# B and C of a Mamba-2 layer from one accumulation group of 128 rows and one tanh

**Trace summary.** One profiled execution on the slowest core, in us unless ns is written; L12 is line 12 of the kernel. 1 busy time (PEld: TensorE's weight loads), 2 busy tenths in 40 slices (PEclk: granted clock), 3 DMA queues, 4 the chain that ended last, 5 costly groups with the idle time before them and its releaser, 6 DMA issues.

```text
span 1699.3 us, 46101 instructions
## 1 busy us (share of the span) xinstructions
PE 1416.2 (83%) x14831; PEld 1206.2 (71%) x14832; DVE 1058.6 (62%) x2840; ACT 846.2 (50%) x1480; POOL 704.2 (41%) x993
## 2 busy tenths in 40 slices
PE   4882478788888888888752599999999999999996
PEld 3782256566666666666641398988889898988996
DVE  3563468888888888888858544444444444444443
ACT  1211356766666666666641255444544454445443
POOL 1000245565666666666543333333333333333331
PEclk9896688999999999999965599999999999999998
DMA  9983123221111111111220011111111111111110
GB/s 224 306 214 109 38 57 101 83 92 46 49 57 56 57 51 57 51 57 51 76 89 14 19 37 42 36 42 39 40 37 42 38 39 38 41 40 41 38 41 12
DMA packets 76564, 110.39 MB, mean 65 GB/s; under 512 B 8785, under 2 KB 62494, under 8 KB 76375
## 3 DMA queue, kind: packets, MB, share of 16 engines
q1 hardware_dynamic: 61256, 72.92, 14.7%
q0 software_dynamic: 12304, 34.28, 6.8%
q10 hardware_dynamic: 2944, 2.42, 0.6%
HBM read 80.56 MB, written 36.16 MB: 69 GB/s over the span
## 4 chain that ended last, share of the span: by engine, by line
PE 60%; DVE 12%; ACT 8%; issue 8%; POOL 1%; DMA 0%; DVEq 0%; ACTq 0%; POOLq 0%
PE ps L1563 20%; PE ps L1422 7%; PE ps L1583 7%; PE ps L1584 6%; PE ps L1585 6%; PE ps L1444 5%; PE ps L1586 2%; DVE arena L486 2%; DVE arena L1090 2%; PE ps L1572 2%; PE ps L1426 2%; DVE arena L1075 1%; DVE arena L1074 1%; ACT arena L804 1%; PE ps L1503 1%
## 5 line engine op out<-in xcount | busy, mean ns | idle before, releaser
L904 ACT ACTIVATE arena<-ps,inv_h 128x768 f32<-128x768 f32 x194 | 172.8, 891 | 372.4 <-PE ps L1563 372.4
L1563 PE MATMUL ps<-arena,w_all 128*128 128x128 f16 (+1 forms) x5820 | 349.3, 220 | 3.2 <-ACT arena L904 2.7
L1563 PEld LDWEIGHTS ps<-arena,w_all 128*128 128x128 f16 (+3 forms) x5820 | 332.2, 98 | 13.1 <-issue 2.8
L1583 PE MATMUL ps<-w_all,arena 128*128 128x192 f16 (+1 forms) x1164 | 287.8, 247 | 2.9 <-DVE arena L1346 2.9
L1585 PE MATMUL ps<-w_all,arena 128*128 128x192 f16 (+1 forms) x1164 | 286.9, 247 | 0.0
L1584 PE MATMUL ps<-w_all,arena 128*128 128x192 f16 (+1 forms) x1164 | 286.9, 247 | 0.0
L729 POOL DMA_INDIRECT out_dram<-arena x97 | 102.5, 1056 | 401.3 <-DVE arena L1341 386.3
L1339 DVE SCALAR_TENSOR_TENSOR arena<-ps,arena 128x192 f32<-128x192 f32 x97 | 40.5, 418 | 276.7 <-PE ps L1586 276.7
L1346 DVE SCALAR_TENSOR_TENSOR arena<-arena,g_scale 128x768 f16<-128x768 f32 x194 | 191.6, 1029 | 2.0 <-ACT arena L907 2.0
L907 ACT ACTIVATE arena<-arena,g_scale 128x768 f16<-128x768 f32 x194 | 181.4, 935 | 7.9
L1444 PEld LDWEIGHTS ps<-arena 128*128 128x128 f32 x1080 | 131.9, 195 | 47.3 <-DVE arena L486 27.8
(11 more groups left out here) (263 smaller groups left out, 2990.9 us busy)
## 6 DMA issues: line engine op xcount, KB each, us to landing
ffn_rows<-arena SPq DMA_DIRECT2D x30, 577.5 KB, 3.3
arena<-h_rows SPq DMA_DIRECT2D x60, 288.0 KB, 3.2
arena<-in_L_ffn_W_dram SPq DMA_DIRECT2D x18, 576.0 KB, 6.2
w_all<-in_x_dram SPq DMA_DIRECT2D x16, 588.0 KB
arena<-in_L_ffn_W_dram SPq DMA_DIRECT2D x18, 384.0 KB, 3.6
arena<-in_L_ffn_W_dram SPq DMA_DIRECT2D x36, 192.0 KB, 4.6
h_rows<-in_txt_dram POOLq DMA_DIRECT2D x1, 6144.0 KB, 31.6
h_rows<-w_all SPq DMA_DIRECT2D x16, 147.0 KB
```

The lines of the kernel that those rows point to most:

```text
L904: act.activation(g32[i].rearrange("p (b f) -> p b f", b=2), ps[:, bank:bank + 2, 0:384], ACT.Gelu, scale=inv_h[:, 0:1]).then_inc(gelu_done ...
L1563: last = nc.tensor.matmul(o, lhs, r, start=m == 0, stop=m == 4)
L1583: nc.tensor.matmul(o, hi, wc(W2hi), start=c == 0, stop=False)
```

**Old kernel.**

- time, median of three runs: 1701.81 us (1694.21 to 1702.83)
- span of the profiled execution: 1699.3 us
- TensorE matmul busy: 1416.2 us, 83%
- VectorE busy: 1058.6 us, 62%
- ScalarE busy: 846.2 us, 50%
- GpSimd busy: 704.2 us, 41%
- granted TensorE clock from 280 to 850 us: 0.97
- TensorE, VectorE, ScalarE busy there (570 us): 486.48, 488.82, 383.94 us

**Reference program.**

```python
def step(h, x_t):
    zxbcdt = x_t @ W_in
    z = zxbcdt[:, :D_INNER]                             # 384
    xBC = zxbcdt[:, D_INNER:D_INNER + CONV_CH]          # 384 + 2 * 64
    dt = zxbcdt[:, D_INNER + CONV_CH:]                  # 6 heads
    xBC = jax.nn.silu(xBC * w_last + conv_b)
    x = xBC[:, :D_INNER].reshape(B, NHEADS, HEADDIM)
    Bm = xBC[:, D_INNER:D_INNER + D_STATE]
    Cm = xBC[:, D_INNER + D_STATE:]
    dt = jax.nn.softplus(dt + dt_bias)
    dA = jnp.exp(dt * A)
    h = h * dA[:, :, None, None] + (dt[:, :, None] * x)[..., None] * Bm[:, None, None, :]
    y = jnp.einsum('bhpn,bn->bhp', h, Cm) + D[None, :, None] * x
    y = y.reshape(B, D_INNER) * jax.nn.silu(z)
    y = y * jax.lax.rsqrt(jnp.mean(y * y, axis=-1, keepdims=True) + EPS) * norm_w
    return (h, (y @ W_out, h))
```

**Patch.**

`proj(3)` multiplies 128 columns of weights at once, so that B stands in rows 0 to 63 and C in rows 64 to 127 of one PSUM bank. One tanh over 128 rows writes to `BC_th`, which is the storage of `G_m`; so ScalarE also waits until the previous group's M is formed from it. VectorE's two multiplies read rows 0 to 63 and 64 to 127 and write both results to rows 0 to 63 of B and C. The tiles of B and C have 128 rows now, of which the upper 64 are set to zero once ahead of the loop, and the matmul that forms G sums over all 128.

```diff
-        Bs = [ar.take(GT * P, D_STATE) for _ in range(2)]
-        Cs = [ar.take(GT * P, D_STATE) for _ in range(2)]
+        Bs = [ar.take(GT * P) for _ in range(2)]
+        Cs = [ar.take(GT * P) for _ in range(2)]
...
         G_m = k3(ar.take(GT * P), P)
+        BC_th = G_m.rearrange("p k t -> p (k t)")
...
-                        act.activation(Bs[par], ps[0:D_STATE, b, 0:384], ACT.Tanh, scale=inv_in[0:D_STATE, 0:1])
-                        act.activation(Cs[par], ps[0:D_STATE, b + 1, 0:384], ACT.Tanh, scale=inv_in[0:D_STATE, 0:1]).then_inc(th_done, 1)
+                        if valid(prv):
+                            at_least(act, M_v, prv.n + 1)
+                            at_least(act, M_g, 2 * (prv.n + 1))
+                        act.activation(BC_th, ps[:, b, 0:384], ACT.Tanh, scale=inv_in[:, 0:1]).then_inc(th_done, 1)
...
+            for half in (*Bs, *Cs):
+                dve.memset(half[D_STATE:P], 0.0)
...
-                        dve.scalar_tensor_tensor(Bs[par], Bs[par], 1.0, ps[0:D_STATE, b, 0:384], ALU.add, ALU.mult)
-                        dve.scalar_tensor_tensor(Cs[par], Cs[par], 1.0, ps[0:D_STATE, b + 1, 0:384], ALU.add, ALU.mult).then_inc(silu_done, 1)
+                        for dst, at in ((Bs[par], 0), (Cs[par], D_STATE)):
+                            last = dve.scalar_tensor_tensor(dst[0:D_STATE], BC_th[at:at + D_STATE], 1.0, ps[at:at + D_STATE, b, 0:384], ALU.add, ALU.mult)
+                        last.then_inc(silu_done, 1)
...
-                            for i in range(2):
-                                c0 = PROJ + i * D_STATE
-                                last = nc.tensor.matmul(ps[0:D_STATE, b + i, 0:384], W[0:n, c0:c0 + D_STATE], T[0:n].rearrange("p k t -> p (k t)"),
-                                                        start=m == 0, stop=m == 4)
+                            last = nc.tensor.matmul(ps[:, b, 0:384], W[0:n, PROJ:IN_W], T[0:n].rearrange("p k t -> p (k t)"),
+                                                    start=m == 0, stop=m == 4)
```

**Effect.** Change in run time: +1.1%.

The changed kernel takes 1718.41 us (median of four runs, 1712.77 to 1723.38) against 1700.19 us before: 1.0109 times as long, 95% interval 1.0078 to 1.014. It is slower by about 18 us; 1698 us had been forecast.

The account below looks back on a forecast made before the run. Each of 30 groups was taken to end by VectorE's nearly gapless path to L1215, which the decay matmul needs. 30 x 0.17 = 5.1 us gained, less at most 2 us of memsets, net about 4: 1698 us, range 1686 to 1705.

Parts of the forecast that it names:

- Five matmuls less give TensorE 0.87 us, most of which turns into waiting: B/C projection, each group: ten matmuls in 1.74 us become five; saving mostly waits for VectorE's L1215; all counting, 1676 us.
- VectorE's first multiply starts 0.17 us earlier, because it waited for the second tanh only that much: L1077, each group: without the second tanh it starts near 524.79 us instead of 524.96, gaining 0.17 us, not 0.56.
- VectorE's two multiplies stay as they are, so the 0.17 us reaches the end of the group: VectorE, each group: both 64-row multiplies kept, no real gap up to L1215; 30 x 0.17 = 5.1 us gained.
- Four memsets ahead of the loop cost at most 2 us: Before the state-space loop: four added memsets, priced by a 0.55 us multiply of that shape, at most 2 us, partly hidden.
- The strongest way to slower is that GpSimd comes earlier and holds VectorE up: 1714 us: GpSimd's earlier subtractions catch another tiny VectorE op: each group loses 0.6 us less 0.17; about 1714 us; slower's chance 0.08.
- The new wait of the tanh for M costs nothing: First tanh, each group: it also waits for the previous group's M, whose forming ends well before; no cost counted.

**Why the prediction was wrong.**

The forecast was 1698 us in a range of 1686 to 1705; measured were 1718.41. **The main cause of the loss is that GpSimd gets ahead of VectorE by 0.05 us at the forming of M.** Both engines wait there for VectorE's product of the decay, and whichever starts first keeps the other out. In 10 of 30 groups, against one before, VectorE's tile took 2.58 us instead of 0.96 (a collision), with TensorE, the y tile and the softplus chain waiting behind it. One wait that makes GpSimd start second brought the changed kernel from 1718.41 to 1703.78 us. Four memsets of one column ahead of the tile, in the kernel without the change, made 18 groups of the profiled execution collide and brought the time to 1775.9 us. The forecast had put what GpSimd's earlier work meets there at nothing.

The Trainium skill, in "SBUF — State Buffer", section "SBUF: two separate sides", says that VectorE operations with two SBUF inputs and GpSimd operations take a shared pair of ports as an exclusive lock, held for the whole instruction by whoever starts first. The traces agree: with GpSimd first VectorE's tile takes 2.58 us, and with VectorE first GpSimd's first tile took 2.61 us at 515.76 us before the change, against 1.82 alone.

Point by point:

- *Five matmuls less give TensorE 0.87 us, most of which turns into waiting.* Right: five took 0.81 us instead of 1.74. With the order of the tiles fixed in both kernels, the change moved the time from 1704.83 to 1703.78 us, within the intervals, where 30 x 0.87 = 26 us would have shown.
- *VectorE's first multiply starts 0.17 us earlier, because it waited for the second tanh only that much.* Right in size: from the first softplus operation to this multiply a group took 1.23 us instead of 1.40.
- *VectorE's two multiplies stay as they are, so the 0.17 us reaches the end of the group.* This step failed first. The second multiply now reads rows 64 to 127 and its neighbours read from row 0; from the first multiply to the y tile it took 1.14 us instead of 0.94, which gives the 0.17 back. The operations are hardly longer (0.54 and 0.56 us); they stopped overlapping, following each other by 0.55 and 0.59 us where it was 0.47. The Trainium skill, in "VectorE: DVE Perf Modes", section "Two Vector instructions with no wait between them", says that an instruction whose input starts in another group of 32 partitions than the last one read from the same memory is held until the earlier ones have finished. The trace agrees: each of the two starts when the operation ahead of it is over.
- *Four memsets ahead of the loop cost at most 2 us.* Right: they took 0.38 us each, some 1.6 us together, and the first tile of M came no later (at 204.67 us instead of 209.30).
- *The strongest way to slower is that GpSimd comes earlier and holds VectorE up: 1714 us.* Of the right kind, but put at the wrong operation, the subtractions and the softplus chain, and given a chance of only 0.08. The subtractions did come earlier, yet in no group did the chain take over 4.1 us, as before; the loss came in GpSimd's next work. That 1714 us is near the measured time is luck: it stands for 0.43 us in each of 30 groups, and what happened was 1.3 us or more in ten. The trace had a warning: of the same ten groups GpSimd's small operation started only 0.05 us behind VectorE's tile of M in nine, and the tenth, in which it came earlier, had already collided and taken 24.5 us instead of 21.1.
- *The new wait of the tanh for M costs nothing.* Nothing in the traces speaks against it: GpSimd's tiles end well before the tanh, 495.02 against 500.26 us in one collided group.

The clock: TensorE's granted clock from 430 to 860 us fell from 0.98 to 0.93 with the change, which looked like a cause. With the order of the tiles fixed the clock is 0.93 as well and the time is 15 us lower (13 by the ratios to the kernel before); there a group with five matmuls took 21.45 us at a mean clock of 1.00 and at 0.92 alike, while with ten matmuls and the same wait it took 21.28 and 22.19 us. After a collision it is otherwise: with five matmuls a collided group took 22.50 us at full clock and up to 27.57 at a mean of 0.75, so part of the loss is matmuls at 1.2 GHz behind a collision. With ten matmuls given back to the changed kernel and 10 collisions, six of the collided groups took 26.3 to 27.5 us, and the kernel took 1733.43 us.

What moves GpSimd can be read in the trace. These are its rows ahead of one such group, whose tile VectorE starts at 494.30 us before the change and at 490.77 us after it: GpSimd's products D x (128x384), then its first small LayerNorm operation (L639, after the change L640):

```profile
490.08 2.40 POOL L682 TENSOR_TENSOR arena<-arena,D_bc 128x384 f32<-128x384 f32 x3
492.56 0.20 POOL L639 TENSOR_SCALAR arena<-arena 128x3 f32<-128x3 f32 x1
```

```profile
485.42 2.40 POOL L683 TENSOR_TENSOR arena<-arena,D_bc 128x384 f32<-128x384 f32 x3
488.53 0.20 POOL L640 TENSOR_SCALAR arena<-arena 128x3 f32<-128x3 f32 x1 [0.71 <-DVE arena L1104]
```

Before, the small operation followed GpSimd's own products and started 1.74 us ahead of VectorE's tile, as in nine of the ten groups. In the changed kernel the products end 2.95 us ahead of the tile instead of 1.82, and the small operation waits for VectorE's statistics alone; it starts 2.24 us ahead here and 2.12 to 2.24 us in the ten collided groups. Of the 0.5 us, 0.3 are the statistics: the next group's first silu comes 0.21 us earlier against the softplus operation, and the tile 0.09 us later. The other 0.2 are the wait for the products, which is gone. The products end earlier because GpSimd's subtractions, released by ScalarE, start 7.99 us ahead of the tile instead of 7.12. With ten matmuls and one tanh they started 7.55 us ahead, with five matmuls and two tanhs 7.81, and 10 and 6 groups collided: either saving is enough.

Three things stay open. VectorE's held multiplies are in all these kernels and were not tried by themselves, so their share in GpSimd's lead is not known. With both engines ready, GpSimd went first by 0.05 us in every second group and VectorE by 0.03 to 0.04 us in the others, which the traces do not explain. And the clock fell behind some collisions and not behind others.

**What to carry to other kernels.**

Where two engines wait for one event before operations that shut each other out, look in every group of the trace at the work that each does just ahead of them. Here GpSimd's small operations came some 0.2 us too late to put GpSimd first, and the change moved them by 0.4 to 0.5 us, while the groups whose tiles already started 0.03 to 0.05 us apart kept their order. Such an order should be fixed, or the collision priced, before anything else is tuned. An engine freed off the critical path does not merely idle; it starts its next work earlier, and the forecast should say what that work meets. When two halves are put into one tile, check which rows the operations behind it read: a change of the starting row between neighbouring operations took away their overlap here.

**What the runs showed of the hardware.**

- VectorE's tile of M (128x768 f32, two SBUF inputs) took 0.96 us when it started first, even by 0.03 us, and 2.46 to 2.59 us when GpSimd was first by 0.05 to 0.17 us. There was nothing in between.
- A tiny GpSimd operation (128x3) took 0.96 us behind VectorE's tile, 0.51 us where it started with VectorE's product of the decay, and 0.19 us where VectorE left it alone.
- VectorE's neighbouring operations on rows starting at 0 and at 64 followed each other by 0.55 and 0.59 us instead of 0.47. On ScalarE two 64x384 tanhs followed each other by 0.59 us on different rows and by 0.47 us on the same ones.
- A lower granted clock did not always cost time. With the order of the tiles fixed, a group with five matmuls of B and C took 21.45 us at a mean clock of 1.00 and of 0.92; with ten it took 21.28 and 22.19 us.
